# A post-norm attention and int8 layer on eight cores: four element-wise steps per row tile move from VectorE to GpSimd

## The chip, the cores and the metric

The kernel runs on the 8 cores of one Trainium2 chip. Each core gets 2 of the 16 sequences and runs the same program on them; the cores exchange nothing. The time is the device time of the slowest core, in microseconds (us). In each core five engines work side by side, each through its own instructions in order: TensorE (PE), VectorE (DVE), ScalarE (ACT), GpSimd (POOL) and SyncE (SP, which here only issues DMAs). They wait for one another through semaphores.

## The reference

Per sequence, x is 2048 tokens of width 1024, with 16 heads of width 64:

```python
q = (x @ Wq.T) / 1024**0.25 ; kk = (x @ Wk.T) / 1024**0.25 ; v = x @ Wv.T
att = softmax(q @ kk^T)               # per head
x = layernorm(x + (att @ v) @ Wu.T + bu)
# int8 layer: quantize each row, integer matmul, scale back
x_scale = max(amax(|x|, row), 1e-6) / 127
x_q = round(x / x_scale)
x = layernorm(x + (x_q @ weight_q.T) * x_scale * weight_scale + bias)
```

## The kernel before

The two sequences of a core run one after the other. Each goes through three stages.

1. Loading and projections (lines 195 to 305). The weights are cast to bf16 by DVE (L198) and x by POOL (L227); PE computes q, k and v for the whole sequence. POOL has no other work in the whole kernel apart from a few memsets.
2. Attention (from L564 on). For each of 4 token groups (`tg`, 512 tokens), each of 8 pairs of heads (`j`) and each of 16 key blocks (`sc`) there is a step: PE makes two score matmuls into `sc_ps` (L564, L569, two buffers), ACT takes the exponential of 1024 columns (L573), and PE, two steps later, makes the two value matmuls (L497, L503) and the two matmuls with ones for the softmax denominator (L508, L513). At the end of each j, ACT forms the reciprocal of the denominator (L520, L531) and DVE scales the result (L535, L540).
3. The rest of the layer, per tile of 128 tokens (16 tiles per sequence, 4 per group). The function `p3_micros` makes a list of 18 small pieces, m1 to m7b with four gaps, for each tile. The lists of a group go into `p3_queue` when the group's attention is done. While the attention of the next group runs, one piece is taken from the queue at every second step (at `sc % 2 == 1`), so the pieces are written between the attention instructions of PE, ACT and DVE. What is left in the queue when the last group's attention is done comes out behind it with nothing between. Per sequence 288 pieces are made and 189 taken during attention (63 in each of groups 1 to 3), so 99 are left: the last nine of one tile, from m5 on, and five whole tiles.

What a tile goes through: m1 loads the tile's rows of x into `xres` (a DMA from SP) and m1 to m2b make the output projection in two halves on PE (L325), each evacuated with its bias by DVE (L343, L354) into `t1`. Then, all on DVE unless said otherwise:

- m2b: z1 = t1 + xres (L357).
- m3: layer-norm statistics of z1 (two `bn_stats`, L363 and L365, then L367, L368).
- m3b: the inverse deviation on ACT (L373, L376), then y (L379), its row maximum (L384) and the quantization scale (L386, L389).
- m4: y times the inverse scale (L392), the cast to int32 that rounds (L394), the cast of this to bf16, called xq here (L395), and ybb = y + bias (L397).
- m5, m5b: eight PE transposes of xq (L406 for the first four, L414), and the copy out of PSUM by DVE (L416).
- m6 to m7a: the int8 layer's matmuls in two halves on PE (L426), each scaled on the way out by DVE (L437, L447) into `f2`; then z2 = f2 + ybb (L452) and its statistics (L454 to L459).
- m7b: ACT's inverse deviation (L464, L467), the normalized output (L470), and its store (a DMA from SP, L476).

Almost all of t1, f2, z1, ybb, y and z2 lie as slices of one tensor named `arena`, so the profile prints them as `arena`. They exist once, not twice; t1 and f2 share their bytes, as do z1 and ybb, and y and z2. `p_ps` is the one PSUM bank through which all matmuls of this stage go. Semaphores: `emit` numbers the instructions of each engine; a DVE, ACT or POOL instruction without `nosync` also waits for all earlier ones of its own engine. The second sequence's loads wait for the end of the first (`bar`).

Of the kernel before, what the change touches and what calls it, by code (L numbers as in the profile page):

```python
# [52 lines left out]
def build_program():  # L53
# [15 lines left out]
    with ExitStack() as ctx:  # L69
# [76 lines left out]
        ring_free = [("pool", 0)] * 10  # L146
        stage_n = [0]
        borrow_free = [("pool", 0)]
        xres_free = [0, 0]
        p1_free = [0, 0, 0, 0]  # L150
        exp_tick = [0, 0]
        attv_tick = [0] * 5
# [82 lines left out]
        for seq in range(NSEQ):  # L235
# [77 lines left out]
            def p3_micros(tg_, tc):  # L313
# [17 lines left out]
                def m1():  # L331
                    st["tl"] = S.emit("sync", lambda s, sq=seq: s.dma_start(
                        out=xres[r][:], in_=x_tm[sq, 128 * tc:128 * (tc + 1), :]),
                        waits=[("dve", xres_free[r]), borrow_free[0]],
                        sem=f"xr{r}")
                    u_half(0, 0, [("dve", bank7[0]), ("dve", outn_done[par])]
                           + list(wu_ready))
# [12 lines left out]
                def m2b():  # L350
                    tpe = u_half(1, 1, [])
                    outn_rd[par] = tpe
                    st["ev1"] = S.emit("vector", lambda v:
                                       v.tensor_tensor(out=t1_v[:, 512:1024], in0=p3_ps[:],  # L354
                                                       in1=bu_sb[:, 512:1024], op=ALU.add),
                                       waits=[("pe", tpe)], nosync=True)
                    tz = S.emit("vector", lambda v: v.tensor_tensor(  # L357
                        out=z1_v[:], in0=t1_v[:], in1=xres[r][:], op=ALU.add),
                        waits=[(f"xr{r}", st["tl"])])
                    xres_free[r] = tz  # L360

                def m3():
                    S.emit("vector", lambda v: v.bn_stats(out=bns1[r][:, 0:6],  # L363
                                                          in_=z1_v[:, 0:512]))
                    S.emit("vector", lambda v: v.bn_stats(out=bns1[r][:, 6:12],  # L365
                                                          in_=z1_v[:, 512:1024]))
                    S.emit("vector", lambda v: v.bn_aggr(out=mv1[r][:], in_=bns1[r][:]))  # L367
                    st["tv1"] = S.emit("vector", lambda v: v.tensor_scalar_add(  # L368
                        out=rin1[r][:], in0=mv1[r][:, 1:2], scalar1=EPS_LN),
                        waits=[("act", rin1_free[r])])  # L370

                def m3b():
# [8 lines left out]
                        scalar2=rstd1[r][:],  # L381
                        op0=ALU.subtract, op1=ALU.mult), waits=[("act", tex)])
                    rstd1_free[r] = ty
                    S.emit("vector", lambda v: v.reduce_max(  # L384
                        out=amx[r][:], in_=y_v[:], axis=AX.X, apply_absolute_value=True))
                    S.emit("vector", lambda v: v.tensor_scalar(  # L386
# [4 lines left out]
                def m4():  # L391
                    S.emit("vector", lambda v: v.tensor_scalar_mul(  # L392
                        out=tq_v[:], in0=y_v[:], scalar1=rxs[r][:]))
                    S.emit("vector", lambda v: v.tensor_copy(out=xqi_v, in_=tq_v[:]))  # L394
                    st["xq"] = S.emit("vector", lambda v: v.tensor_copy(  # L395
                        out=xqb_v, in_=xqi_v))
                    st["ybb"] = S.emit("vector", lambda v: v.tensor_tensor(  # L397
                        out=ybb_v[:], in0=y_v[:], in1=bia_sb[:], op=ALU.add))

                def m5():  # L400
                    for jj in range(4):
                        waits = []
                        if jj == 0:
                            waits = [("dve", st["ev1"]), ("dve", st["xq"]), setup_ld]
                        S.emit("tensor", lambda te, o=128 * jj:
                               te.transpose(xqT_ps[:, o:o + 128],  # L406
                                            xqb_v[:, o:o + 128], ident_sb[:]),
                               waits=waits)

                def m5b():  # L410
                    tpe = 0
                    for jj in range(4, KC):
                        tpe = S.emit("tensor", lambda te, o=128 * jj:
                                     te.transpose(xqT_ps[:, o:o + 128],  # L414
                                                  xqb_v[:, o:o + 128], ident_sb[:]))
                    st["xqT"] = S.emit("vector", lambda v: v.tensor_copy(  # L416
                        out=xqT_v, in_=xqT_ps[:]), waits=[("pe", tpe)], nosync=True)

# [26 lines left out]
                def m7a():  # L445
# [3 lines left out]
                        in1=wsc_sb[:, 512:1024], op0=ALU.mult, op1=ALU.mult),  # L449
                        waits=[("pe", tpe)], nosync=True)  # L450
                    bank7[0] = dq
                    S.emit("vector", lambda v: v.tensor_tensor(  # L452
                        out=z2_v[:], in0=f2_v[:], in1=ybb_v[:], op=ALU.add))
                    S.emit("vector", lambda v: v.bn_stats(out=bns2[r][:, 0:6],  # L454
                                                          in_=z2_v[:, 0:512]))
                    S.emit("vector", lambda v: v.bn_stats(out=bns2[r][:, 6:12],
                                                          in_=z2_v[:, 512:1024]))
                    S.emit("vector", lambda v: v.bn_aggr(out=mv2[r][:], in_=bns2[r][:]))
# [233 lines left out]
```

How the kernel before makes its waits and increments, by code:

```python
            def replay(eng_name, eng):  # L604
                own = ENG_SEM[eng_name]
                last_wait = {}
                self_serial = eng_name in ("vector", "scalar", "gpsimd")
                k = 0
                for builder, waits, sname, inc, nosync in S.ops[eng_name]:
                    if self_serial and k > 0 and not nosync:
                        eng.wait_ge(sem[own], k)
                    k += inc
                    for w_sem, val in waits:
                        if w_sem == own:
                            continue
                        if last_wait.get(w_sem, -1) >= val:
                            continue
                        eng.wait_ge(sem[w_sem], val)
                        last_wait[w_sem] = val
                    builder(eng).then_inc(sem[sname], inc)
# [3 lines left out]
            @block.sync  # L624
            def _(se):
                replay("sync", se)
                se.wait_ge(sem["st"], total_st)
```

## Time and profile before

| | |
|---|---|
| Time, median of 2 runs | 2111.82 us (2111.22 to 2112.41) |
| The profiled execution | 2117.49 us |
| Its span on the slowest core (core 0) | 2116.0 us |
| Spans of the other cores | 2090.6 to 2111.8 us |
| Busy, core 0: PE / ACT / DVE / POOL | 1638.7 / 1058.0 / 792.7 / 39.3 us |
| Mean granted TensorE clock, core 0 | 0.891 |

The time is that of the slowest core; the span is from its first to its last instruction in the trace. The busy share is an average over the stages, whose limits differ. An instruction's row in a timeline has its start, its length, its engine and line, and in brackets how long its engine was idle before it and what it waited for. The clock is the share of full speed (2.4 GHz) that was granted to TensorE: 1.00 is 2.4 GHz, 0.50 is 1.2 GHz.

### The profile page before, as it was taken

To read this page: it belongs to the slowest core of one execution; us is meant where nothing else is said; L and a number is where in the kernel's file an instruction comes from. 1 tells how busy PE (TensorE), PEld (TensorE's weight loads), DVE (VectorE), ACT (ScalarE), POOL (GpSimd) and SP (SyncE) were. 2 spreads that over 40 slices of the span, in tenths; PEclk is the share of its full clock that TensorE was granted. 3 is DMA by queue.
4 is the path that set the end of the run, shared out by engine and by line. 5 is a ranking of instruction groups with operands and counts; after the bars stand their busy time and mean duration, and the time that the engine had idled before them with its cause. 6 is when DMAs were issued, how large, how long until landed. Compare 5 with 4: busy or idle time off the path is not lost.

```text
span 2116.0 us, 25156 instructions; the slowest of 8 cores (2090.6 to 2116.0 us)
## 1 busy us (share of the span) xinstructions
PE 1638.7 (77%) x8960; PEld 532.3 (25%) x8960; DVE 792.7 (37%) x1232; ACT 1058.0 (50%) x1281; POOL 39.3 (2%) x69
## 2 busy tenths in 40 slices
PE   0999799889989888834309887998899898888343
PEld 0434222222222222211104332222222222222111
DVE  2344301234434344454523443012344343444545
ACT  0000299777878777600000002997778787776000
POOL 1200000000000000000011000000000000000000
PEclk9999899999999999966659998998999999988656
DMA  9421000000100000011093210000001000000110
GB/s 268 131 80 35 25 1 1 1 21 21 38 23 21 21 21 20 21 40 40 20 266 112 80 35 25 1 1 1 21 21 40 21 21 21 21 20 21 40 40 30
DMA packets 39864, 89.20 MB, mean 42 GB/s; under 512 B 4544, under 2 KB 6592, under 8 KB 39744
## 3 DMA queue, kind: packets, MB, share of 16 engines
q1 hardware_dynamic: 39744, 87.61, 13.9%
q8 instruction: 75, 1.23, 0.2%
q14 instruction: 45, 0.37, 0.1%
HBM read 70.81 MB, written 16.78 MB: 41 GB/s over the span
## 4 chain that ended last, share of the span: by engine, by line
PE 61%; DVE 15%; ACT 10%; DMA 8%; issue 5%; DVEq 0%; SPq 0%; POOL 0%; ACTq 0%; POOLq 0%
PE sc_ps L564 12%; PE op L497 12%; PE sc_ps L261 10%; PE den_ps L508 8%; ACT exp L573 7%; PE p_ps L426 7%; PE p_ps L325 5%; PE sc_ps L299 5%; DVE amx L384 2%; ACT dtmp L520 2%; DMA stage<-x_fm 1%; DVE arena L379 1%; DMA stage<-wq 1%; DMA stage<-wk 1%; DVE arena L392 1%
## 5 line engine op out<-in xcount | busy, mean ns | idle before, releaser
L573 ACT ACTIVATE exp<-sc_ps 128x1024 bf16<-128x1024 f32 x1024 | 980.3, 1043 | 452.4 <-PE sc_ps L569 445.7
L564 PE MATMUL sc_ps<-q_sb,k_sb 64*128 64x512 bf16 x1024 | 401.6, 393 | 49.7 <-ACT exp L573 23.9
L497 PE MATMUL op<-exp,v_aug 128*64 128x512 bf16 x1024 | 426.2, 416 | 1.3 <-ACT exp L573 1.3
L508 PE MATMUL den_ps<-exp,ones 128*64 128x512 bf16 x1024 | 402.2, 393 | 31.7 <-ACT dtmp L520 31.6
L503 PE MATMUL op<-exp,v_aug 128*64 128x512 bf16 x1024 | 426.2, 416 | 0.0
L569 PE MATMUL sc_ps<-q_sb,k_sb 64*128 64x512 bf16 x1024 | 408.2, 399 | 0.0
L513 PE MATMUL den_ps<-exp,ones 128*64 128x512 bf16 x1024 | 403.9, 394 | 0.0
L261 PE MATMUL sc_ps<-arena,wslot 128*128 128x512 bf16 x1024 | 230.6, 389 | 127.8 <-POOL arena L227 117.0
L564 PEld LDWEIGHTS sc_ps<-q_sb,k_sb 64*128 64x128 bf16 x1024 | 95.0, 93 | 489.5 <-issue 489.5
L426 PE MATMUL p_ps<-wslot,arena 128*128 128x512 bf16 x512 | 161.2, 456 | 28.2 <-DVE arena L416 14.2
L325 PE MATMUL p_ps<-wslot,arena 128*128 128x512 bf16 x512 | 145.4, 418 | 47.9 <-DVE arena L343 32.9
L497 PEld LDWEIGHTS op<-exp,v_aug 128*64 128x64 bf16 x1024 | 109.8, 107 | 272.5 <-issue 271.2
L535 DVE TENSOR_TENSOR arena<-op,rdp 64x512 bf16<-64x512 f32 x64 | 43.7, 682 | 357.4 <-ACT rdp L531 357.4
L261 PEld LDWEIGHTS sc_ps<-arena,wslot 128*128 128x128 bf16 x1024 | 102.0, 100 | 255.8 <-issue 141.1
L406 PE MATMUL p_ps<-ident_sb,arena 128*128 128x128 bf16 x128 | 17.1, 280 | 171.2 <-DVE arena L395 171.2
L573 ACT ACT_TABLE_LOAD x1 | 1.3, 1283 | 251.5 <-PE sc_ps L569 251.5
L508 PEld LDWEIGHTS den_ps<-exp,ones 128*64 128x64 bf16 x1024 | 114.0, 111 | 48.3 <-issue 48.3
L299 PE MATMUL sc_ps<-wslot,arena 128*128 128x512 bf16 x512 | 115.3, 389 | 10.6 <-DVE v_aug L305 10.6
L464 ACT ACTIVATE rln<-rin 128x1 f32<-128x1 f32 x32 | 7.1, 223 | 226.5 <-DVE rin L459 226.5
L513 PEld LDWEIGHTS den_ps<-exp,ones 128*64 128x64 bf16 x1024 | 114.0, 111 | 0.0
L503 PEld LDWEIGHTS op<-exp,v_aug 128*64 128x64 bf16 x1024 | 109.8, 107 | 0.0
L569 PEld LDWEIGHTS sc_ps<-q_sb,k_sb 64*128 64x128 bf16 x1024 | 95.1, 93 | 0.0
(52 smaller groups left out, 1079.2 us busy)
## 6 DMA issues: line engine op xcount, KB each, us to landing
xres<-x_tm SPq DMA_DIRECT2D x32, 512.0 KB, 4.3
out<-out_t SPq DMA_DIRECT2D x32, 512.0 KB, 2.9
stage<-x_fm SPq DMA_DIRECT2D x26, 256.0 KB, 8.4
xres<-x_fm SPq DMA_DIRECT2D x26, 256.0 KB, 8.7
xres<-wq SPq DMA_DIRECT2D x14, 256.0 KB, 8.8
stage<-wk SPq DMA_DIRECT2D x14, 256.0 KB, 8.4
xres<-wu SPq DMA_DIRECT2D x14, 256.0 KB, 7.8
stage<-wq SPq DMA_DIRECT2D x12, 256.0 KB, 8.5
```

What stands on the lines that cost most here:

```text
L261: te.matmul(p, wslot[sl][:, wo:wo + 128], x_fmb[:, xo:xo + 512], start=st_, stop=sp),
L299: te.matmul(p, x_fmb[:, xo:xo + 128], wslot[0][:, wo:wo + 512], start=st_, stop=sp),
L325: te.matmul(p3_ps[:], outn[p][:, oo:oo + 128], wslot[1][:, wo:wo + 512], start=st_, stop=sp),
L426: te.matmul(p3_ps[:], xqT_v[:, xo:xo + 128], wslot[0][:, wo:wo + 512], start=st_, stop=sp),
L497: te.matmul(op[0:64, :], v_aug[:, vo:vo + 64], exp_sb[b][:, 0:512], start=st_, stop=sp, tile_position=(0, 0), skip_group_check=True),
L503: te.matmul(op[64:128, :], v_aug[:, vo:vo + 64], exp_sb[b][:, 512:1024], start=st_, stop=sp, tile_position=(0, 64), skip_group_check=True))
L508: te.matmul(den_ps[0:64, :], ones128[:, 0:64], exp_sb[b][:, 0:512], start=st_, stop=sp, tile_position=(0, 0), skip_group_check=True),
L513: te.matmul(den_ps[64:128, :], ones128[:, 0:64], exp_sb[b][:, 512:1024], start=st_, stop=sp, tile_position=(0, 64), skip_group_check=True))
L535: ttA = S.emit("vector", lambda v, h=hA, p=par: v.tensor_tensor(out=outn[p][(h % 2) * 64:(h % 2) * 64 + 64, 512 * (h // 2):512 * (h // 2) ...
L564: te.matmul(sc_ps[b][:, 0:512], k_sb[0:64, ko:ko + 128], q_sb[0:64, qo:qo + 512], start=True, stop=True),
L569: te.matmul(sc_ps[b][:, 512:1024], k_sb[64:128, ko:ko + 128], q_sb[64:128, qo:qo + 512], start=True, stop=True))
L573: te_ = S.emit("scalar", lambda s_, b=sbuf_i, e=ebuf: s_.activation(out=exp_sb[e][:], in_=sc_ps[b][:], func=AF.Exp), waits=[("pe", t2m), ( ...
```

## The change

Four steps of a tile are issued to POOL (`gpsimd`) instead of DVE: z1 (L357 before, L358 after), the cast xq (L395, L400), ybb (L397, L403) and z2 (L452, L461). Their readers now wait for POOL's semaphore: the first `bn_stats` of each norm on DVE, the first transpose on PE, and SP's next load into the `xres` buffer. POOL's instructions wait for the DVE instructions that make their inputs, and xq also for the last transpose of the tile before, which reads the buffer that it writes.

```diff
-                    tz = S.emit("vector", lambda v: v.tensor_tensor(
+                    tz = S.emit("gpsimd", lambda v: v.tensor_tensor(
                         out=z1_v[:], in0=t1_v[:], in1=xres[r][:], op=ALU.add),
-                        waits=[(f"xr{r}", st["tl"])])
-                    xres_free[r] = tz
+                        waits=[(f"xr{r}", st["tl"]), ("dve", st["ev1"])])
+                    st["tz"] = tz
+                    xres_free[r] = ("pool", tz)
...
                     S.emit("vector", lambda v: v.bn_stats(out=bns1[r][:, 0:6],
-                                                          in_=z1_v[:, 0:512]))
+                                                          in_=z1_v[:, 0:512]),
+                           waits=[("pool", st["tz"])])
...
-                    S.emit("vector", lambda v: v.tensor_copy(out=xqi_v, in_=tq_v[:]))
-                    st["xq"] = S.emit("vector", lambda v: v.tensor_copy(
-                        out=xqb_v, in_=xqi_v))
-                    st["ybb"] = S.emit("vector", lambda v: v.tensor_tensor(
-                        out=ybb_v[:], in0=y_v[:], in1=bia_sb[:], op=ALU.add))
+                    ti = S.emit("vector", lambda v: v.tensor_copy(
+                        out=xqi_v, in_=tq_v[:]))
+                    st["xq"] = S.emit("gpsimd", lambda v: v.tensor_copy(
+                        out=xqb_v, in_=xqi_v),
+                        waits=[("dve", ti), ("pe", prev_t5[0])])
+                    st["ybb"] = S.emit("gpsimd", lambda v: v.tensor_tensor(
+                        out=ybb_v[:], in0=y_v[:], in1=bia_sb[:], op=ALU.add),
+                        waits=[("dve", ti), ("dve", st["ty"]), setup_ld])
...
-                            waits = [("dve", st["ev1"]), ("dve", st["xq"]), setup_ld]
+                            waits = [("dve", st["ev1"]), ("pool", st["xq"]),
+                                     setup_ld]
...
-                    S.emit("vector", lambda v: v.tensor_tensor(
-                        out=z2_v[:], in0=f2_v[:], in1=ybb_v[:], op=ALU.add))
+                    tz2 = S.emit("gpsimd", lambda v: v.tensor_tensor(
+                        out=z2_v[:], in0=f2_v[:], in1=ybb_v[:], op=ALU.add),
+                        waits=[("dve", dq)])
                     S.emit("vector", lambda v: v.bn_stats(out=bns2[r][:, 0:6],
-                                                          in_=z2_v[:, 0:512]))
+                                                          in_=z2_v[:, 0:512]),
+                           waits=[("pool", tz2)])
```

On DVE, in a tile behind the attention, from the scaling of y to the second norm's statistics, the program before has:

```order
L392 TENSOR_SCALAR arena<-arena,rxs 128x1024 [waits dve]
L394 CAST arena<-arena 128x1024 [waits dve]
L395 CAST arena<-arena 128x1024 [waits dve]
L397 TENSOR_TENSOR arena<-arena,bia_sb 128x1024 [waits dve]
L416 COPY arena<-p_ps 128x1024 [waits pe]
L437 SCALAR_TENSOR_TENSOR arena<-p_ps,xsv,wsc_sb 128x512 [waits pe]
L447 SCALAR_TENSOR_TENSOR arena<-p_ps,xsv,wsc_sb 128x512 [waits pe]
L452 TENSOR_TENSOR arena<-arena 128x1024 [waits dve]
L454 BN_STATS bns_1<-arena 128x6 [waits dve]
```

The changed program has at the same place on DVE:

```order
L396 TENSOR_SCALAR arena<-arena,rxs 128x1024 [waits dve]
L398 CAST arena<-arena 128x1024 [waits dve]
L425 COPY arena<-p_ps 128x1024 [waits pe]
L446 SCALAR_TENSOR_TENSOR arena<-p_ps,xsv,wsc_sb 128x512 [waits pe]
L456 SCALAR_TENSOR_TENSOR arena<-p_ps,xsv,wsc_sb 128x512 [waits pe]
L464 BN_STATS bns_1<-arena 128x6 [waits dve,pool]
```

Three instructions of the stretch left DVE (the fourth, z1, leaves it ahead of L363), and the statistics now wait for POOL. Nothing else changed its order on DVE.

On POOL, the changed program has, from z1 of one tile to z1 of the next:

```order
L358 TENSOR_TENSOR arena<-arena,xres 128x1024 [waits pool,xr1,dve]
L400 CAST arena<-arena 128x1024 [waits pool,dve,pe]
L403 TENSOR_TENSOR arena<-arena,bia_sb 128x1024 [waits pool]
L461 TENSOR_TENSOR arena<-arena 128x1024 [waits pool,dve]
L358 TENSOR_TENSOR arena<-arena,xres 128x1024 [waits pool,xr0,dve]
```

The program before has no POOL instruction there. Each tile's z1, xq, ybb and z2 now stand in this order, each behind the one before; 32 tiles make 128 instructions.

## Rows read from the trace of the kernel before

**Rows 1.** The first line of the profile's page.

```profile
span 2116.0 us, 25156 instructions; the slowest of 8 cores (2090.6 to 2116.0 us)
```

**Rows 2.** Busy time by stretch: engines' busy us (instructions), PE clock, DMA share, GB/s.

```profile
256.00:376.00 120.00, 112.08 (x728) 32.44 (x726) 9.64 (x14) 118.45 (x135) 0.00 (x0) 1.00 0.00 1
400.00:880.00 480.00, 431.80 (x2598) 124.36 (x2596) 192.69 (x289) 378.50 (x453) 0.00 (x0) 0.95 0.07 23
...
900.00:1057.00 157.00, 65.35 (x200) 22.21 (x198) 82.49 (x126) 4.46 (x22) 0.00 (x0) 0.65 0.11 34
1958.00:2116.00 158.00, 64.64 (x203) 22.09 (x201) 84.05 (x127) 4.46 (x22) 0.00 (x0) 0.65 0.11 37
```

**Rows 3.** Waits in 898 to 1057 us: us in total, times, longest.

```profile
ACT rln L464 <- DVE rin L459: 113.2, 6, 19.9
PE p_ps L406 <- DVE arena L395: 55.1, 5, 12.3
```

**Rows 4.** Timeline of one tile behind the attention, from z2 to z2.

```profile
929.37 0.75 DVE L447 SCALAR_TENSOR_TENSOR arena<-p_ps,xsv,wsc_sb 128x512 f32<-128x512 f32 x1 [3.82 <-PE p_ps L426]
930.23 1.23 DVE L452 TENSOR_TENSOR arena<-arena 128x1024 f32<-128x1024 f32 x1
...
930.27 1.89 PE L325 MATMUL p_ps<-wslot,arena 128*128 128x512 bf16 x8 [1.00 <-DVE arena L447]
...
935.12 0.68 DVE L343 TENSOR_TENSOR arena<-p_ps,bu_sb 128x512 f32<-128x512 f32 x1
...
940.07 1.23 DVE L357 TENSOR_TENSOR arena<-arena,xres 128x1024 f32<-128x1024 f32 x1 [0.17 <-DMA xres<-x_tm]
...
948.58 0.69 DVE L395 CAST arena<-arena 128x1024 bf16<-128x1024 int32 x1
...
949.42 0.58 PE L406 MATMUL p_ps<-ident_sb,arena 128*128 128x128 bf16 x4 [10.33 <-DVE arena L395]
...
949.80 0.63 PE L414 MATMUL p_ps<-ident_sb,arena 128*128 128x128 bf16 x4
950.54 0.69 DVE L416 COPY arena<-p_ps 128x1024 bf16<-128x1024 bf16 x1
...
960.49 1.23 DVE L452 TENSOR_TENSOR arena<-arena 128x1024 f32<-128x1024 f32 x1
```

**Rows 5.** Groups over the span: count, busy us, mean ns, idle before.

```profile
L357 DVE TENSOR_TENSOR arena<-arena,xres 128x1024 f32<-128x1024 f32 x32 | 39.2, 1225 | 11.5 <-DMA xres<-x_tm 6.7 <-DVE arena L354 4.8
...
L395 DVE CAST arena<-arena 128x1024 bf16<-128x1024 int32 x32 | 22.2, 694 | 3.3
L406 PE MATMUL p_ps<-ident_sb,arena 128*128 128x128 bf16 x128 | 17.1, 280 | 171.2 <-DVE arena L395 171.2
L227 POOL CAST arena<-stage 128x512 bf16<-128x512 f32 x26 | 15.9, 613 | 52.9 <-DMA stage<-x_fm 52.4
L129 POOL MEMSET ones<- 128x64 bf16 x1 | 0.2, 151 | 0.4 <-POOLq L54 0.4
```

**Rows 6.** Timeline inside the attention: xq, the first transposes, and ACT's exponentials.

```profile
459.94 0.69 DVE L395 CAST arena<-arena 128x1024 bf16<-128x1024 int32 x1
...
460.78 0.38 PE L406 MATMUL p_ps<-ident_sb,arena 128*128 128x128 bf16 x4 [3.01 <-DVE arena L395]
...
462.16 1.02 ACT L573 ACTIVATE exp<-sc_ps 128x1024 bf16<-128x1024 f32 x1 [2.98 <-PE sc_ps L569]
```

**Rows 7.** Timeline inside the attention: the tightest meeting of DVE's L459 and ACT's L464.

```profile
481.46 0.15 DVE L459 TENSOR_SCALAR rin<-mv 128x1 f32<-128x1 f32 x1
...
482.42 0.25 ACT L464 ACTIVATE rln<-rin 128x1 f32<-128x1 f32 x1
```

**Rows 8.** As rows 2, around two waits for xq inside the attention.

```profile
455.00:470.00 15.00, 11.64 (x68) 3.38 (x66) 6.41 (x9) 9.65 (x13) 0.00 (x0) 0.89 0.00 1
502.00:517.00 15.00, 11.44 (x62) 3.26 (x60) 6.41 (x9) 8.98 (x10) 0.00 (x0) 0.77 0.00 0
```

More of the change, by code:

```diff
@@ L148, in build_program @@
         borrow_free = [("pool", 0)]
-        xres_free = [0, 0]
+        xres_free = [("pool", 0), ("pool", 0)]
+        prev_t5 = [0]
         p1_free = [0, 0, 0, 0]
@@ L333, in m1 @@
                         out=xres[r][:], in_=x_tm[sq, 128 * tc:128 * (tc + 1), :]),
-                        waits=[("dve", xres_free[r]), borrow_free[0]],
+                        waits=[xres_free[r], borrow_free[0]],
                         sem=f"xr{r}")
@@ L383, in m3b @@
                     rstd1_free[r] = ty
+                    st["ty"] = ty
                     S.emit("vector", lambda v: v.reduce_max(
@@ L415, in m5b @@
                                                   xqb_v[:, o:o + 128], ident_sb[:]))
+                    prev_t5[0] = tpe
                     st["xqT"] = S.emit("vector", lambda v: v.tensor_copy(
```

## The prediction

> **What bounds the kernel now.** I read the cores first. The spans of the eight lie between 2090.6 and 2116.0 us [rows 1], within 1.2%, so core 0 can stand for all. Next I read the busy times by stretch, because one average hides three regimes [rows 2]. In the first token group ACT is busy 118 of 120 us: the exponentials bound it and DVE is almost free. From 400 to 880 us, where pieces of the tiles are threaded in, PE is busy 432 of 480 us and ACT 379. From 900 to 1057 us, and again from 1958 to the end, no engine is busy for much more than half of the time (DVE 82 of 157, PE 65): this is a serial stretch. Its end is set by the chain of one tile, one engine after the other.
>
> The waits say the same [rows 3]: ACT waits 113 us for the second norm's statistics, six times, and PE 55 us for xq, five times. So a sequence has six z2, five z1 and five xq in the serial stretch (the sixth tile enters it at m5). The timeline of one such tile repeats after 30.26 us, from 930.23 to 960.49 [rows 4]. The reader should see there that z2 is followed by a DVE chain that ends in L343 at 935.12, while PE's eight matmuls beside it take 1.89 us from 930.27: PE is done first, so z2 is on the path. z1 (L357 at 940.07) stands between PE's second half and the statistics, which everything later in the tile needs; it is on the path. PE starts the transposes 0.15 us after xq ends (949.27), after 10.33 us of idleness; xq is on the path.
>
> Inside the attention only one of the four steps is on the path. PE, which must run its instructions in order, waits 3.01 us for xq, and ACT then has no scores and is idle 2.98 us [rows 6]. Over the whole span this wait comes 171.2 us in total [rows 5], in every one of the 32 tiles. DVE is busy only 193 of 480 us there [rows 2], so relieving it shortens no queue that anyone stands in.
>
> **The change, part by part.** It takes 4 of DVE's instructions per tile away, about 4.4 us (three adds of 1.23 and a cast of 0.69), and gives them to POOL. It adds no DMA and moves none past another; the `xres` load now waits for a z1 of two tiles ago, which is long over.
>
> *What they cost on POOL.* No row shows a two-input POOL instruction. The nearest rows are POOL's one-input cast of 512 columns, 613 ns, and a memset of 64 columns, 151 ns [rows 5]. The difference is 462 ns for 448 columns, 1.03 ns a column, on some 85 ns that don't depend on the size. A one-input pass over 1024 columns then takes 0.085 + 1.055 = 1.14 us. For an add I take two such passes, since it reads twice as much: 0.085 + 2.11 = 2.20 us. It is bounded below by 1.14 us (both inputs are read at once) and above by three passes, 3.25 us (the write is a pass too). I take the middle one: a pass seems to cost what it reads, as the memset, which reads nothing, gives no sign of a dearer write. For the cast from int32 to bf16 I take 1.14 us, that of the fp32 cast; bounds 0.69 (as on DVE) and 2.20.
>
> The Trainium skill (GPSIMD Engine Reference, § 3.1 Elementwise — side-by-side cycle accounting) speaks against the change: a two-input add is nearly twice as slow there as on VectorE, 1.96 times at 2048 fp32 columns. No run here shows it yet. With that ratio an add would take 2.40 us by its rule, an estimate, and the sum below would be some 4.4 us larger.
>
> *z1 and z2.* In the serial stretch, 2 x (5 + 6) = 22 adds lie on the path. Each grows from 1.225 us [rows 5] to 2.20, so 0.975 more: 22 x 0.975 = 21.5 us. Handing over from DVE to POOL and back: a follow-up on DVE itself takes 0.11 us (L447 ends at 930.12, L452 starts at 930.23 [rows 4]), the handover of xq from DVE to PE 0.15 us. I add 0.05 each, 1 us; at most 0.1 per side, 4 us.
> Inside the attention they are covered. The tightest place is z2: L459 ends at 481.61 and ACT takes L464 at 482.42, 0.81 us later [rows 7]. z2 is 0.975 later, so ACT would stand 0.2 us there; this tight case comes four times (one tile in five), and no wait of ACT for L459 or L368 stands in the trace of this stage now: under 1 us. What then stands behind the waiting `bn_stats` on DVE is L535/L540, which has most of a j to spare.
>
> *xq.* It is on the path in all 32 tiles. 1.14 instead of 0.694 is 0.446 more: 32 x 0.446 = 14.3 us. PE's wait of 3.01 becomes about 3.45 us, and ACT starves by as much.
>
> *ybb.* On DVE it lay beside the transposes: L414 ends at 950.43 and L416 starts at 950.54, only 0.11 later, the usual distance [rows 4]. So its going brings L416 forward by nothing. On POOL it follows xq and is over after 2.2 us, while PE has two times eight matmuls to make before z2 needs it, 9.9 us from L416 to L452. Nothing, both ways. That cover would go only if an add took over 8 us.
>
> *The clock.* After a wait for xq the granted clock falls. Around the wait at 460.78 it is 0.89 over 15 us, thus 0.11 x 15 x 2 = 3.3 us at 1.2 GHz; around the wait at 507.31, equally 3.01 us long, it is 0.77, thus 6.9 us at 1.2 GHz [rows 8]. PE is the bound there, so a microsecond at half speed costs half a microsecond: 1.7 us for the short, 3.4 for the long stretch. A longer wait can turn short ones into long ones. There are 21 such waits inside the attention; none turning costs 0, all of them 21 x 1.7 = 36 us. Since waits of one length show both, a growth by 0.45 us should turn few: I take one in eight, 4 us. The Trainium skill (TensorE: Matmul & The Clock Gate, § Part 1: The HAM clock gate (the "warmup" mystery)) says that the throttled state is the default and that activity releases it. The fall after an idle PE agrees with it, but it gives no price here.
>
> **Sum.** 21.5 + 1 + 14.3 + 4 = 41 us. Against the profiled execution's own 2117.5 us that is 2158; that execution lies 5.7 us above the median of the runs shown, so against the median I get 2111.8 + 41 = 2153 us, 1.9% slower. About 2%, 42 us, is what a measurement of this kernel can tell from no change; my forecast is just inside.
>
> **The rivals.**
> *A: the clock decides.* Each wait for xq grows past the point at which the clock falls for the longer stretch, in half of the 21 places: 10.5 x 1.7 = 18 instead of 4 us, so +55, 2167 us. For it: equal waits already give both lengths [rows 8], so they stand at a border. Against it: the whole attention stage with tiles runs at 0.95 [rows 2], so there is little slow time as yet.
> *B: dear adds.* POOL needs three passes, 3.25 us: 22 x 2.02 = 44 instead of 21.5, +64, 2176 us. For it: nothing in the trace; against it: the cheap memset.
> *C: cheap adds.* Both inputs come at once, 1.14 us: 22 x -0.085 = -2 instead of 21.5; xq stays. +17, 2129 us. For it: the trace has only a one-input price. Against it: twice as many bytes.
> *D: not slower.* POOL keeps DVE's pace in both, xq at 0.69 us and adds at 1.14: -2 us for the adds, 0 for xq, no longer waits for PE and so no clock term; 2110 us. It decides from the point where xq on POOL takes under 0.8 us with adds under 1.2. Against it: POOL's cast needed 0.613 us for half the columns, where DVE does all 1024 in 0.694 [rows 5]. A relief of DVE can't bring it about either, as shown for L416.
>
> **How the numbers follow.** The forecast (add near 2.2 us, cast near 1.1, a little clock; +32 to +52, 2144 to 2164 us) gets 0.62. As its middle lies at 41 and the bound at 42, I split it 0.37 within 2% and 0.25 beyond. A gets 0.16, B 0.06, C 0.13, D 0.03. Slower by over 2%: 0.25 + 0.16 + 0.06 = 0.47. Within: 0.37 + 0.13 + 0.02 (D) = 0.52. Nothing here gives faster by over 2%; I leave 0.01 of D for what I don't see. The range reaches from 2132, so that half of C is inside, to 2174, just short of B; outside lie half of C, B, D and the ends of the others, some 2 in 10.
>
> **What would show it.** After: the adds on POOL at 2.2 us, the cast at 1.14; a serial tile of 30.26 + 2 x 1.02 + 0.45 = 32.7 us; PE's total wait for xq 171.2 + 14 + what z1 adds in the serial stretch (10 x 1), some 195 us; ACT's wait before L464 in the serial stretch longer by 1.5 us each (xq and z2); DVE's busy time down by 32 x 4.37 = 140 us with no stage shorter for it; the 15 us around the waits at the same mix of 0.89 and 0.77. I am wrong if the attention stage with tiles grows by much more than 21 x 0.45 = 9 us (clock, A), or if an add is not near 2.2 us (B, C), or if ACT waits inside the attention for L459 or L368 (a stall that I left out).

## The result and the profile after

| | before | after |
|---|---|---|
| Ratio of times, 95% interval | 1 | 1.0159 (1.0123 to 1.0195) |
| Median of all runs | 2115.5 us | 2149.6 us |
| The profiled execution | 2117.5 us | 2154.3 us |
| Spans of the cores | 2090.6 to 2116.0 us | 2121.5 to 2152.8 us |

The changed kernel is slower by 1.6%, some 34 us, which is within 2% and inside the range; the forecast was 41 us. (The medians take in runs with a disturbed clock, so the ratio is what counts.)

The groups of the four moved steps and of the transposes behind xq, in the profile after, core 1; the last figures are the idle time before them and what ended it:

```profile
L461 POOL TENSOR_TENSOR arena<-arena 128x1024 f32<-128x1024 f32 x32 | 75.1, 2346 | 383.1 <-DVE arena L456 383.1
L403 POOL TENSOR_TENSOR arena<-arena,bia_sb 128x1024 f32<-128x1024 f32 x32 | 75.1, 2346 | 4.7 <-POOL arena L400 0.2
L358 POOL TENSOR_TENSOR arena<-arena,xres 128x1024 f32<-128x1024 f32 x32 | 75.0, 2345 | 1038.3 <-DVE arena L355 1009.3 <-DMA xres<-x_tm 29.1
L400 POOL CAST arena<-arena 128x1024 bf16<-128x1024 int32 x32 | 33.2, 1036 | 315.6 <-DVE arena L398 315.6
...
L414 PE MATMUL p_ps<-ident_sb,arena 128*128 128x128 bf16 x128 | 17.3, 282 | 193.7 <-POOL arena L400 193.7
```

Against [rows 5], an add took 2.346 us on POOL instead of 1.225 on DVE (I had taken 2.20), and the cast 1.036 instead of 0.694 (taken: 1.14). PE's wait for xq rose from 171.2 to 193.7 us; the forecast was 195.

The Trainium skill's ratio of 1.96 for such an add at 2048 columns (GPSIMD Engine Reference, § 3.1 Elementwise — side-by-side cycle accounting) comes close: 2.346 / 1.225 is 1.92 here, at 1024.

One tile of the last serial stretch, core 1 after, from the second half of the output projection to z2's statistics; it answers to [rows 4]:

```profile
1991.18 0.69 DVE L355 TENSOR_TENSOR arena<-p_ps,bu_sb 128x512 f32<-128x512 f32 x1 [3.83 <-PE p_ps L326]
1992.04 2.34 POOL L358 TENSOR_TENSOR arena<-arena,xres 128x1024 f32<-128x1024 f32 x1 [9.03 <-DVE arena L355]
1994.47 0.69 DVE L365 BATCH_NORM_STATS2 bns<-arena 128x6 f32<-128x512 f32 x1 [2.60 <-POOL arena L358]
...
2001.21 0.69 DVE L398 CAST arena<-arena 128x1024 int32<-128x1024 f32 x1
2002.10 1.04 POOL L400 CAST arena<-arena 128x1024 bf16<-128x1024 int32 x1 [7.73 <-DVE arena L398]
2003.28 0.58 PE L414 MATMUL p_ps<-ident_sb,arena 128*128 128x128 bf16 x4 [12.21 <-POOL arena L400]
2003.28 2.35 POOL L403 TENSOR_TENSOR arena<-arena,bia_sb 128x1024 f32<-128x1024 f32 x1
...
2013.49 0.75 DVE L456 SCALAR_TENSOR_TENSOR arena<-p_ps,xsv,wsc_sb 128x512 f32<-128x512 f32 x1 [3.82 <-PE p_ps L435]
2014.39 2.34 POOL L461 TENSOR_TENSOR arena<-arena 128x1024 f32<-128x1024 f32 x1 [8.76 <-DVE arena L456]
...
2016.83 0.69 DVE L464 BATCH_NORM_STATS2 bns<-arena 128x6 f32<-128x512 f32 x1 [2.59 <-POOL arena L461]
```

The reader should follow the brackets: DVE stands idle 2.6 us before each of the two `bn_stats`, PE 12.2 us before the transposes (10.3 in [rows 4]). The chain passes through POOL three times. ybb (2003.28 to 2005.63) is beside PE's work and holds nobody. The handovers can be read too: DVE's cast ends at 2001.90 and POOL's starts at 2002.10, 0.20 us later, where DVE followed itself in 0.11; POOL to PE takes 0.14, POOL to DVE 0.09. DVE's busy time fell by 139 us over the span (653.5 instead of 792.7) without any stage becoming shorter for it.

To see where time went in a run, I cut each core's span at the first and the last exponential (L573 and its like) of each sequence and take the mean of the eight cores. The same cuts serve for all kernels here, in us (one profiled execution of each; the kernels are described below):

| kernel | load 1 | attention 1 | serial 1 + load 2 | attention 2 | serial 2 |
|---|---|---|---|---|---|
| before | 250.8 | 633.8 | 413.3 | 633.0 | 172.2 |
| after | 251.9 | 636.9 | 424.6 | 639.6 | 184.0 |
| xq alone | 247.4 | 648.6 | 418.3 | 648.4 | 177.9 |
| adds alone | 249.5 | 633.7 | 419.9 | 634.4 | 180.2 |
| ybb alone | 245.9 | 632.8 | 405.3 | 633.9 | 171.7 |
| xq and ybb | 246.0 | 636.0 | 411.7 | 637.9 | 174.3 |
| xq, ybb later | 248.5 | 637.9 | 411.8 | 638.9 | 172.5 |
| load ahead | 249.2 | 632.3 | 409.9 | 632.2 | 168.5 |
| split | 249.3 | 632.7 | 384.8 | 632.1 | 146.3 |
| split, all on DVE | 248.7 | 634.8 | 383.7 | 634.2 | 147.0 |

The loads differ by up to 6 us between profiles without any change in their code, so only the attention columns and the last serial stretch are read closely. By these cuts a sequence has ten of its waits for xq inside the attention and six behind it; the sixth belongs to the tile that straddles the border. After against before: the attention stages +3.1 and +6.6 us, the last serial stretch +11.8, the first with its load +11.3.

### The profile page after: what moved, and what is told of

It reads as the page before. It is cut to its first block, busy times and chain, and to the rows that moved or that the text cites. A ratio compares the mean times of both kernels' runs of the same rounds, so it can differ in the third digit from the quotient of the medians.

```text
span 2152.8 us, 25376 instructions; the slowest of 8 cores (2121.5 to 2152.8 us)
## 1 busy us (share of the span) xinstructions
PE 1641.0 (76%) x8960; PEld 533.5 (25%) x8960; DVE 653.5 (30%) x1104; ACT 1057.6 (49%) x1281; POOL 297.7 (14%) x197
## 4 chain that ended last, share of the span: by engine, by line
PE 60%; DVE 11%; ACT 10%; DMA 7%; issue 6%; POOL 4%; SPq 0%; DVEq 0%; POOLq 0%; ACTq 0%
PE sc_ps L575 12%; PE op L508 12%; PE sc_ps L262 10%; PE den_ps L519 8%; ACT exp L584 7%; PE p_ps L435 7%; PE p_ps L326 5%; PE sc_ps L300 5%; DVE amx L388 2%; ACT dtmp L531 2%; POOL arena L400 2%; POOL arena L461 1%; DVE arena L382 1%; DVE arena L396 1%; POOL arena L358 1%
## 5 line engine op out<-in xcount | busy, mean ns | idle before, releaser
L358 POOL TENSOR_TENSOR arena<-arena,xres 128x1024 f32<-128x1024 f32 x32 | 75.0, 2345 | 1038.3 <-DVE arena L355 1009.3
L575 PEld LDWEIGHTS sc_ps<-q_sb,k_sb 64*128 64x128 bf16 x1024 | 95.0, 93 | 490.1 <-issue 490.1
L508 PEld LDWEIGHTS op<-exp,v_aug 128*64 128x64 bf16 x1024 | 109.9, 107 | 271.6 <-issue 270.6
L414 PE MATMUL p_ps<-ident_sb,arena 128*128 128x128 bf16 x128 | 17.3, 282 | 193.7 <-POOL arena L400 193.7
L461 POOL TENSOR_TENSOR arena<-arena 128x1024 f32<-128x1024 f32 x32 | 75.1, 2346 | 383.1 <-DVE arena L456 383.1
```

What stands on the lines that cost most here:

```text
L461: tz2 = S.emit("gpsimd", lambda v: v.tensor_tensor(out=z2_v[:], in0=f2_v[:], in1=ybb_v[:], op=ALU.add), waits=[("dve", dq)])
L508: te.matmul(op[0:64, :], v_aug[:, vo:vo + 64], exp_sb[b][:, 0:512], start=st_, stop=sp, tile_position=(0, 0), skip_group_check=True),
L575: te.matmul(sc_ps[b][:, 0:512], k_sb[0:64, ko:ko + 128], q_sb[0:64, qo:qo + 512], start=True, stop=True),
```

## The experiments

The diffs show the instructions that move. Where a reader's wait follows its instruction to the other engine, that line is mostly left out.

**xq alone on GpSimd.** z1, ybb and z2 stay on VectorE.

```diff
-                    S.emit("vector", lambda v: v.tensor_copy(out=xqi_v, in_=tq_v[:]))
-                    st["xq"] = S.emit("vector", lambda v: v.tensor_copy(
-                        out=xqb_v, in_=xqi_v))
+                    ti = S.emit("vector", lambda v: v.tensor_copy(
+                        out=xqi_v, in_=tq_v[:]))
+                    st["xq"] = S.emit("gpsimd", lambda v: v.tensor_copy(
+                        out=xqb_v, in_=xqi_v),
+                        waits=[("dve", ti), ("pe", prev_t5[0])])
```

> Only xq goes to GpSimd; z1, ybb and z2 stay on VectorE. Theory 1 (sum along the path): the cast on GpSimd took 1.036 us instead of 0.694, and the trace of the changed kernel shows 0.20 us from VectorE's last cast to it instead of 0.10; so 32 x 0.44 = +14 us (ratio 1.007): +4.8 us in each attention stage (11 waits), +2.2 us in each serial stretch (5 waits). Rival (the clock): each longer wait of TensorE also lengthens its slow stretch by 1.7 us in half of the places; then each attention stage grows by 4.8 + 9 = +14 us and the whole by +32 us (1.015).

Measured: 1.0195 (1.0170 to 1.0219), +41 us. This is more than the whole change costs, and three times what I expected. The groups of this run, core 3:

```profile
L397 POOL CAST arena<-arena 128x1024 bf16<-128x1024 int32 x32 | 65.2, 2037 | 1912.3 <-DVE arena L395 1912.3
L400 DVE TENSOR_TENSOR arena<-arena,bia_sb 128x1024 f32<-128x1024 f32 x32 | 39.2, 1225 | 3.3
...
L410 PE MATMUL p_ps<-ident_sb,arena 128*128 128x128 bf16 x128 | 18.3, 295 | 216.4 <-POOL arena L397 216.4
```

And its timeline in a tile:

```profile
2002.79 0.69 DVE L395 CAST arena<-arena 128x1024 int32<-128x1024 f32 x1
2003.59 1.22 DVE L400 TENSOR_TENSOR arena<-arena,bia_sb 128x1024 f32<-128x1024 f32 x1
2003.68 2.03 POOL L397 CAST arena<-arena 128x1024 bf16<-128x1024 int32 x1 [29.84 <-DVE arena L395]
...
2005.86 0.59 PE L410 MATMUL p_ps<-ident_sb,arena 128*128 128x128 bf16 x4 [12.11 <-POOL arena L397]
```

The same cast that takes 1.036 us in the changed kernel takes 2.037 here, in all 32 tiles. The difference is what runs beside it: ybb is on DVE again and starts 0.09 us ahead of the cast. ybb itself keeps its 1.225 us. It ends at 2004.81, the cast at 2005.71, 0.90 us later, about what the cast takes by itself. Both are released by the same VectorE cast, and VectorE follows itself in 0.11 us where GpSimd follows it in 0.20, so ybb is always the first. The Trainium skill has a rule for this (SBUF — State Buffer, § Who interferes with whom): a VectorE instruction with two SBUF inputs and a GpSimd instruction that reads SBUF need the same port, and the one that comes first keeps it for its whole length. The trace agrees with that order of events. The prediction leaves the rule out; the changed kernel moves all three VectorE adds of a tile that have two SBUF inputs, so it doesn't bear on it.

Both theories as written are wrong on this run. But it settles the question of the clock: PE's wait grew by 45.2 us in 32 tiles, 1.41 us each, and the attention stages by 14.8 and 15.4 us, against 10 x 1.41 = 14.1. The loss is the wait itself; a wait that is longer by three times the change's 0.44 brings at most some 1 us more in a whole stage.

**Theory 2: the cast meets ybb.** Two runs test it: one takes ybb to GpSimd as well, behind the cast, the other leaves it on VectorE and writes it later. In the first, z2 then waits for GpSimd's ybb. The second has exactly the same instructions on the same engines as the run of xq alone.

```diff
 # xq and ybb: on top of xq alone
-                    st["ybb"] = S.emit("vector", lambda v: v.tensor_tensor(
-                        out=ybb_v[:], in0=y_v[:], in1=bia_sb[:], op=ALU.add))
+                    st["ybb"] = S.emit("gpsimd", lambda v: v.tensor_tensor(
+                        out=ybb_v[:], in0=y_v[:], in1=bia_sb[:], op=ALU.add),
+                        waits=[("dve", ti), setup_ld])
...
 # xq, ybb later: on top of xq alone, in m5b instead of m4
                     st["xqT"] = S.emit("vector", lambda v: v.tensor_copy(
                         out=xqT_v, in_=xqT_ps[:]), waits=[("pe", tpe)], nosync=True)
+                    st["ybb"] = S.emit("vector", lambda v: v.tensor_tensor(
+                        out=ybb_v[:], in0=y_v[:], in1=bia_sb[:], op=ALU.add))
```

> xq and ybb go to GpSimd, z1 and z2 stay on VectorE. Theory 2 (why xq alone cost 41 us: VectorE's ybb starts 0.09 us ahead of GpSimd's cast, and the cast then takes 2.037 us instead of 1.036): with ybb behind the cast on GpSimd the two don't run together, the cast takes 1.04 us again, and the whole is the 14 us of xq less the 4.6 us that ybb alone gave: +9 us (1.004 to 1.005), each attention stage +4 to +7 us instead of the +15 of xq alone. Rival (an int32 to bf16 cast on GpSimd is slow by itself, or the clock makes the loss): +35 us or more again.

> Only xq goes to GpSimd, as in the run of xq alone, but VectorE's ybb is written behind the copy of the transposes out of PSUM (L416) instead of ahead of it. Same engines, same instructions, another moment. Theory 2: the cast takes 1.04 us, TensorE's total wait for xq falls from 216 to about 185 us, and the ratio from 1.0195 to 1.005 to 1.007. Rival (moving the cast costs that much wherever ybb runs): the ratio stays at 1.019.

Measured: xq and ybb 1.0043 (1.0016 to 1.0070); xq with ybb later 1.0056 (1.0028 to 1.0085). The groups of the two, xq and ybb first:

```profile
L397 POOL CAST arena<-arena 128x1024 bf16<-128x1024 int32 x32 | 33.2, 1037 | 1832.8 <-DVE arena L395 1832.8
...
L411 PE MATMUL p_ps<-ident_sb,arena 128*128 128x128 bf16 x128 | 17.1, 280 | 180.4 <-POOL arena L397 180.4
```

And ybb later:

```profile
L421 DVE TENSOR_TENSOR arena<-arena,bia_sb 128x1024 f32<-128x1024 f32 x32 | 39.2, 1225 | 3.3
L397 POOL CAST arena<-arena 128x1024 bf16<-128x1024 int32 x32 | 33.3, 1040 | 1914.4 <-DVE arena L395 1914.4
...
L408 PE MATMUL p_ps<-ident_sb,arena 128*128 128x128 bf16 x128 | 17.1, 280 | 185.4 <-POOL arena L397 185.4
```

Both ratios are as forecast: the cast is back at 1.04 us, and PE's wait falls from 216.4 to 180.4 and 185.4 us. (The attention stages of xq and ybb grew by 2.2 and 4.9 us, the first less than the 4 to 7 expected.) Moving one line of ybb, with nothing else changed, is worth 1.4%, 29 us (some 2 us of it because ybb leaves VectorE's queue in the two border tiles, as under ybb alone below). The meeting of the two engines is shown to be the cause. That it is the second SBUF input of ybb that matters is the Trainium skill's account; no run puts another VectorE instruction beside the cast. So of the 41 us that the cast costs with ybb beside it, some 12 are GpSimd's own pace and 29 the collision.

**z1 and z2 alone on GpSimd.** In the changed kernel, xq and ybb are put back (and the first transpose waits for VectorE again):

```diff
-                    st["xq"] = S.emit("gpsimd", lambda v: v.tensor_copy(
-                        out=xqb_v, in_=xqi_v),
-                        waits=[("dve", ti), ("pe", prev_t5[0])])
-                    st["ybb"] = S.emit("gpsimd", lambda v: v.tensor_tensor(
-                        out=ybb_v[:], in0=y_v[:], in1=bia_sb[:], op=ALU.add),
-                        waits=[("dve", ti), ("dve", st["ty"]), setup_ld])
+                    st["xq"] = S.emit("vector", lambda v: v.tensor_copy(
+                        out=xqb_v, in_=xqi_v))
+                    st["ybb"] = S.emit("vector", lambda v: v.tensor_tensor(
+                        out=ybb_v[:], in0=y_v[:], in1=bia_sb[:], op=ALU.add))
```

> Only z1 and z2 go to GpSimd; xq and ybb stay on VectorE. Theory 1: 22 adds behind the attention cost 2.346 - 1.226 = 1.12 us more each: +25 us (1.012), 12.3 us in each serial stretch and nothing in the attention stages. Rival: inside the attention z2 (1.12 us later against 0.81 us of room in four tiles) holds ACT and, through it, TensorE: the attention stages grow too, by 3 us or more each.

Measured: 1.0091 (1.0067 to 1.0115), +19 us. The attention stages stand at 633.7 and 634.4 us, within 1.4 us of before, so the rival falls: the adds are covered there. (From 260 to 880 us ACT's L472, the L464 of before, waits for DVE twice, 0.6 us in all.) But the last serial stretch grew by 8.0 us only, not 12.3. Two things gave something back. One is TensorE's clock. The last serial stretch by engine, PE's busy time first, then (before the DMA share) its granted clock; before:

```profile
1944.50:2116.00 171.50, 71.99 (x228) 24.75 (x224) 90.48 (x138) 5.69 (x24) 0.00 (x0) 0.65 0.10 34
```

and with the adds on GpSimd, core 0 too:

```profile
1946.00:2125.90 179.90, 68.41 (x228) 24.51 (x228) 77.55 (x127) 5.83 (x25) 25.74 (x11) 0.69 0.10 32
```

For the same 228 matmuls and transposes PE was busy 3.6 us less, at a clock of 0.69 instead of 0.65, though it stood idle for longer. Within the stretch, the group of the int8 layer's matmuls shows it; before and then with the adds moved:

```profile
L426 PE MATMUL p_ps<-wslot,arena 128*128 128x512 bf16 x96 | 39.1, 581 | 13.1 <-DVE arena L416 7.1 <-DVE arena L437 6.0
```

```profile
L432 PE MATMUL p_ps<-wslot,arena 128*128 128x512 bf16 x96 | 33.7, 514 | 13.1 <-DVE arena L422 7.1 <-DVE arena L443 6.0
```

581 and 514 ns are means over matmuls at the two clock levels: a burst of eight takes 1.89 us where the granted clock is 1.00 (2.4 GHz), and 3.57 where it is 0.50 (1.2 GHz). Two bursts of before, TensorE alone:

```profile
1988.40:1990.40 2.00, 1.89 (x8) 1.00 0.00 0
2009.50:2013.20 3.70, 3.57 (x8) 0.50 0.00 0
```

Not every burst counts. The first half of the output projection runs beside the second norm of the tile before ([rows 4]: 1.89 us from 930.27, while DVE is busy until L343), so its length costs nothing. Without these bursts, core 0's matmuls and transposes of the stretch take 56.7 us instead of 58.8, 2.1 less. The other thing is the load of xres: in the kernel before, z1 started 2.97 us in all after the evacuations L354 of this stretch, because it waited for the load's DMA; with z1 on the slower chain it started 0.72 us after them. Together 12.3 - 2.1 - 2.2 = 8.0 against the 7.9 us by which core 0's stretch grew. Why the bursts meet the full clock more often here isn't tested.

**ybb alone on GpSimd.**

```diff
-                    st["ybb"] = S.emit("vector", lambda v: v.tensor_tensor(
-                        out=ybb_v[:], in0=y_v[:], in1=bia_sb[:], op=ALU.add))
+                    st["ybb"] = S.emit("gpsimd", lambda v: v.tensor_tensor(
+                        out=ybb_v[:], in0=y_v[:], in1=bia_sb[:], op=ALU.add),
+                        waits=[("dve", st["xq"]), setup_ld])
...
+                        waits=[("pool", st["ybb"])])   # on z2
```

> Only ybb goes to GpSimd. Theory 1: it was covered and stays covered; 0, but for the one tile per sequence at the end of the attention, where VectorE had ybb, L535 and L540 in a row ahead of L416: up to 1.2 us less each, together 0 to -2.4 us (0.999 to 1.000). Rival (VectorE's queue matters): 1.23 us less on VectorE in each of 32 tiles shows as -10 us or more. Rival (the two engines disturb one another): VectorE's instructions beside ybb get longer and the time grows.

Measured: 0.9978 (0.9963 to 0.9993), -4.6 us (1.5 to 7.8 less). The one place that I named shows it. DVE at the end of the first attention, core 0, before:

```profile
888.42 0.69 DVE L395 CAST arena<-arena 128x1024 bf16<-128x1024 int32 x1
889.22 1.23 DVE L397 TENSOR_TENSOR arena<-arena,bia_sb 128x1024 f32<-128x1024 f32 x1
890.36 0.68 DVE L535 TENSOR_TENSOR arena<-op,rdp 64x512 bf16<-64x512 f32 x1
...
891.79 0.69 DVE L416 COPY arena<-p_ps 128x1024 bf16<-128x1024 bf16 x1
```

and with ybb moved, core 0:

```profile
878.57 0.69 DVE L395 CAST arena<-arena 128x1024 bf16<-128x1024 int32 x1
879.18 0.68 DVE L537 TENSOR_TENSOR arena<-op,rdp 64x512 bf16<-64x512 f32 x1
...
880.61 0.69 DVE L417 COPY arena<-p_ps 128x1024 bf16<-128x1024 bf16 x1
```

From xq's start to the copy's start it takes 3.37 us before and 2.04 after, 1.33 less, once per sequence: 2.7 us. In the other tiles nothing is queued there that matters. 2.7 us is inside the interval; whether the other 1.9 are real isn't settled.

**The load of xres one tile ahead.** In the kernel before, the DMA of the next tile's rows is issued in m4 instead of that tile's own m1. This run was made after the split version described below, to see how much of that version's gain is the load's.

```diff
                 def m4():
+                    if tc + 1 < NTC:
+                        load_xres(tc + 1)
```

(`load_xres` is m1's DMA as a function; m1 keeps it for the first tile alone.)

> The kernel before with one edit: the load of xres is issued one tile ahead. Theory: z1 waited 6.7 us in all for that load, all behind the attention, so -3 to -7 us (0.997 to 0.9985). Rival: the load's place matters more, and it explains the 25 us that the split version gained over its forecast: 0.99 or less.

Measured: 0.9964 (0.9940 to 0.9989), -7.6 us (2 to 13 less), a little beyond the theory's 7 us; the rival's 0.99 falls. The last serial stretch falls by 3.7 us, of which the load's waits are 1.2; the rest is again TensorE's bursts, as the table further down shows.

**The split version.** This run was planned together with xq alone, the adds alone and ybb alone, before their results were known. Its idea is that a step on GpSimd costs only where it is waited for. So z1 and z2 are cut in halves of 512 columns: the first is made on GpSimd while TensorE works on the second half, and its `bn_stats` follows at once. Only the second half's add and `bn_stats` are left uncovered, and they stay on VectorE. xq stays there too; ybb is on GpSimd; the load is issued ahead. The edit at z2 (z1 likewise, behind L343):

```diff
                     st["dqA"] = S.emit("vector", ...)
+                    tza = S.emit("gpsimd", lambda v: v.tensor_tensor(
+                        out=z2_v[:, 0:512], in0=f2_v[:, 0:512],
+                        in1=ybb_v[:, 0:512], op=ALU.add),
+                        waits=[("dve", st["dqA"])])
+                    S.emit("vector", lambda v: v.bn_stats(out=bns2[r][:, 0:6],
+                                                          in_=z2_v[:, 0:512]),
+                           waits=[("pool", tza)])
...
                     S.emit("vector", lambda v: v.tensor_tensor(
-                        out=z2_v[:], in0=f2_v[:], in1=ybb_v[:], op=ALU.add))
-                    S.emit("vector", lambda v: v.bn_stats(out=bns2[r][:, 0:6],
-                                                          in_=z2_v[:, 0:512]))
+                        out=z2_v[:, 512:1024], in0=f2_v[:, 512:1024],
+                        in1=ybb_v[:, 512:1024], op=ALU.add))
```

> z1 and z2 are cut in halves of 512 columns: the first half goes to GpSimd right behind the first half's evacuation, with its bn_stats on VectorE, while TensorE makes the second half; the second half stays on VectorE. ybb is on GpSimd, xq on VectorE, and the load of xres is issued one tile ahead. Theory 1 (a step on GpSimd costs only where nothing covers it): TensorE's eight matmuls of the second half take 1.9 to 3.6 us, the half add on GpSimd about 1.2 and the bn_stats 0.70, so both are covered and each of the 22 uncovered adds falls from 1.23 + 0.10 + 0.70 to about 0.69: 22 x 1.33 = -29 us, and the load ahead gives up to 6.7 us: -30 to -36 us (0.983 to 0.986). Rival: the covered half add on GpSimd still delays VectorE (it waits in its queue for it, ahead of the second evacuation): the gain is half or less, -15 us (0.993), or none.

Measured: 0.9732 (0.9706 to 0.9757), -57 us, against the 30 to 36 that I expected. The last serial stretch, core 0, around z2 and by engine:

```profile
1962.18 0.75 DVE L452 SCALAR_TENSOR_TENSOR arena<-p_ps,xsv,wsc_sb 128x512 f32<-128x512 f32 x1 [3.82 <-PE p_ps L441]
1963.08 1.26 POOL L456 TENSOR_TENSOR arena<-arena 128x512 f32<-128x512 f32 x1 [4.18 <-DVE arena L452]
1963.08 3.57 PE L441 MATMUL p_ps<-wslot,arena 128*128 128x512 bf16 x8 [1.00 <-DVE arena L452]
1964.44 0.69 DVE L460 BATCH_NORM_STATS2 bns<-arena 128x6 f32<-128x512 f32 x1 [1.51 <-POOL arena L456]
1966.76 0.75 DVE L469 SCALAR_TENSOR_TENSOR arena<-p_ps,xsv,wsc_sb 128x512 f32<-128x512 f32 x1 [1.62 <-PE p_ps L441]
1967.61 0.69 DVE L474 TENSOR_TENSOR arena<-arena 128x512 f32<-128x512 f32 x1
1968.41 0.69 DVE L477 BATCH_NORM_STATS2 bns<-arena 128x6 f32<-128x512 f32 x1
1969.21 0.21 DVE L479 BATCH_NORM_AGGREGATE mv<-bns 128x2 f32<-128x12 f32 x1
```

```profile
1904.00:2050.30 146.30, 64.55 (x228) 23.56 (x228) 77.43 (x132) 5.69 (x24) 27.98 (x17) 0.72 0.10 36
```

The half add and its statistics (1963.08 to 1965.13) lie wholly inside PE's 3.57 us. From the end of the second scaling (1967.51) to the aggregation it takes 1.70 us, where before it took 3.02: 1.32 less, the forecast's 1.33, and so 11 x 1.33 = 14.6 us of the 25.9 by which this stretch fell. The rest is mostly TensorE's clock: on core 0 the same 228 instructions keep PE busy 64.55 us instead of 71.99, at a clock of 0.72 instead of 0.65. Of the bursts that somebody waits for, those of the output projection's second half changed most. One of before and one of the split version, core 0 both:

```profile
1994.13 3.19 PE L325 MATMUL p_ps<-wslot,arena 128*128 128x512 bf16 x8 [3.79 <-DVE arena L343]
```

```profile
1996.73 1.89 PE L333 MATMUL p_ps<-wslot,arena 128*128 128x512 bf16 x8 [2.46 <-DVE arena L349]
```

In the kernel before, PE mostly stood idle 3.79 us ahead of this burst (2.10 at the least), until DVE had finished the second norm of the tile before and evacuated the first half. In the last stretch 1 of 40 such bursts on the eight cores took 1.89 us, and their mean was 2.97. In the split version that norm is shorter by 1.33 us, PE stood idle at most 2.46 us, and all 40 took 1.89 us. This is read from the traces; no run changes the idle time alone. Averaged over the cores, the bursts on the path fell by 9.0 us, the load's waits by 0.8, and ybb's leaving gives 1.3 at the border: with the 14.6, 25.7 of 25.9 us.

**The split version, all on VectorE.** Both half adds and ybb on VectorE.

```diff
-                    tza = S.emit("gpsimd", lambda v: v.tensor_tensor(
+                    S.emit("vector", lambda v: v.tensor_tensor(
                         out=z2_v[:, 0:512], in0=f2_v[:, 0:512],
...
```

> The split version with nothing on GpSimd: both half adds, their bn_stats and ybb on VectorE. Theory: the gain is from the place of the first halves, not from their engine; the half add is shorter on VectorE (0.69 instead of 1.26 us) and covered by either, ybb on VectorE costs back up to the 4.6 us that ybb alone gave; 0.973 to 0.976. Rival: it needed the second engine (VectorE is late for the second evacuation with all of it in its queue): 0.98 or more.

Measured: 0.9750 (0.9699 to 0.9800); the serial stretch takes 147.0 us against 146.3. The two can't be told apart within half a percent. The gain comes from when the first halves are made, and hardly from which engine makes them. What goes beyond the load ahead's 7.6 us came with the split; the split wasn't run without the load ahead.

**What the last serial stretch adds up to.** Mean of the eight cores, us against before. *Steps* is what the moved or cut instructions add to the chain: 11 adds of 1.12, five xq of 0.43 (1.43 beside ybb), or 11 halves of -1.33. *Bursts* is the time of TensorE's matmuls and transposes that somebody waits for, 59.9 us before. *Load* is the time from the evacuation L354 to z1. *Border* is the time from the cast L394 to the copy L416 in the tile that straddles the end of the attention, 3.48 us before.

| kernel | steps | bursts | load | border | sum | measured |
|---|---|---|---|---|---|---|
| after | +14.5 | -0.7 | -1.2 | -1.0 | +11.6 | +11.8 |
| xq alone | +7.2 | -1.4 | -0.1 | 0.0 | +5.7 | +5.7 |
| adds alone | +12.3 | -3.0 | -1.2 | 0.0 | +8.1 | +8.0 |
| ybb alone | 0 | +0.4 | -0.1 | -1.3 | -1.0 | -0.5 |
| xq and ybb | +2.2 | +1.2 | -0.6 | -1.0 | +1.8 | +2.1 |
| xq, ybb later | +2.2 | -1.2 | +0.2 | -1.0 | +0.2 | +0.3 |
| load ahead | 0 | -2.6 | -1.2 | 0.0 | -3.8 | -3.7 |
| split | -14.6 | -9.0 | -0.8 | -1.3 | -25.7 | -25.9 |
| split, all on DVE | -14.6 | -9.4 | -1.5 | 0.0 | -25.5 | -25.2 |

The four terms close to within 0.5 us for every kernel. The bursts are the term that no forecast here had.

## Why the prediction was right, point by point

**What bounds it.** Right. In the attention only xq was on the path, in the serial stretches z1, z2 and xq. The runs show it: the adds alone leave the attention stages as they were, xq lengthens both. The wait of ACT inside the attention that I named as a sign of being wrong does appear, but it is as small as forecast: from 260 to 880 us 0.9 us in all, in two places.

**The price of an add.** A pass per input, 2.20 us, was the right one of the three; measured 2.346. With this length the term of 21.5 us would have been 22 x 1.12 = 24.7. The adds alone cost 19. So the larger error is not the add but what I held fixed beside it: in the last stretch PE's bursts on the path gave back 3.0 us and the load's waits 1.2.

**The price of xq.** Its length was 1.036 us, not 1.14; with the handover (0.20 instead of 0.11) a tile pays 0.43, as the forecast's 0.446 had it. For the term of 14.3 us two runs show 12 us (1.0056) with ybb later and 9 us (1.0043) with ybb on GpSimd too; both also have the border's gain from ybb in them.

**The clock in the attention.** The 4 us were a guess and the runs don't show them: a wait longer by 1.41 us in every tile cost 15 us per stage, hardly more than the waits. The attention stages of the changed kernel grew by 9.7 us together, where PE's 20 waits inside them grew by 9.0 (mean of the cores). I had counted 21; there are 20 inside and 12 behind, by the last exponentials. Rival A falls. The clock did matter, in the stage where I had not priced it: by -0.7 us per stretch in the changed kernel, and from +1.2 to -9.4 in the others.

**ybb.** "Nothing, both ways" is wrong by some 3 to 5 us. I read one tile in the serial stretch, where L416 stands 0.11 us behind the transposes. In the one tile per sequence that straddles the end of the attention, ybb, L535 and L540 stood in DVE's queue ahead of L416, and there its going is worth 1.3 us each (1.0 in the changed kernel, where the slower cast takes 0.4 back). What I called covered was also more than hidden: had xq been moved alone, the ybb left on DVE would have cost 29 us.

**Sum.** By the two parts, 19 (adds) + 9 (xq and ybb) = 28 us; the change itself shows 34, between 26 and 41. The parts agree with the whole within their intervals, and the table names most of what lies between: the bursts gave back 3.0 us per stretch with the adds alone, but 0.7 in the changed kernel. The forecast of 41 lies 7 us above. Of its terms the adds were 3 us too low and the clock 4 us too high; put at nothing without being looked at were the bursts and the load (together -1.9 us in the last stretch) and ybb at the border. That these small errors have both signs is luck and helps the total; what decided it, the length of the two instructions and where they are waited for, was right. Rivals B, C and D each needed another length of an instruction and fell with the first group lines.

## What to carry to other kernels

Before moving a step to a slower engine, ask of each stage whether anybody waits for the step: ybb was free to move, z1 and z2 (1.12 us longer each) cost only where the stage was a chain, xq everywhere. Look also at what runs on VectorE in the same microsecond: a two-input VectorE instruction started just ahead of a GpSimd cast doubled its time, and writing it behind the transposes' copy, some 3 us later, cured it. Where a chain is too long, cutting the last step so that its first half runs beside the matmuls was worth 2.5 to 2.7% on either engine, 0.4% of it from the load ahead. And check what a change does to TensorE's idle time between bursts: more than a third of the split version's gain in the last stretch was time that TensorE's bursts gave back.

## What the runs showed of the hardware

- A GpSimd cast of 1024 columns from int32 to bf16 took 1.036 us alone and 2.037 us when VectorE's add of two SBUF tensors had started 0.09 us earlier; the add kept its 1.225 us. The profile prints the blocked time as part of the cast's own length, and its bracket names only the cast L395 that released it, so a longer mean of the same form is the only sign of it in these views.
- A two-input fp32 add on GpSimd took 2.346 us for 1024 columns and 1.265 for 512, so by these two sizes 2.16 us per 1024 columns on some 0.18 us that don't depend on the size. The split version's groups:

```profile
L352 POOL TENSOR_TENSOR arena<-arena,xres 128x512 f32<-128x512 f32 x32 | 40.5, 1265 | 1020.9 <-DVE arena L349 1020.9
L456 POOL TENSOR_TENSOR arena<-arena 128x512 f32<-128x512 f32 x32 | 40.5, 1265 | 220.6 <-DVE arena L452 220.6
```

- In a serial stretch with bursts of matmuls the granted clock followed the rhythm of the chain: 0.65, 0.69 and 0.72 for the same TensorE work in stretches of 171.5, 179.9 and 146.3 us. The longer of the first two was the faster one for TensorE. A burst of eight matmuls took from 1.89 us (clock 1.00) to 3.57 (clock 0.50). Changes of 0.4 to 2.7 us per tile elsewhere in the chain moved the bursts on the path by between +1.2 and -9.4 us per stretch of 60.
